# The first stage of an audio tower rebuilt: inputs loaded and split once, positions and bias as a matmul, the feed-forward's norm inside each tile

### What is the reference?

```python
# x (64, 202, 128); 24 patches of 16 rows at stride 8; everything fp32
patches = x[:, idx, :].reshape(B, 24, 16 * 128)
emb = einsum('bnf,fd->bnd', patches, W) + b + pos_embed[:, :24, :]   # (64, 24, 256)
# L0 attention: within one patch position, over the 64 batch entries
xn = layernorm(emb); s = softmax(xn @ xn.T / 16); h = emb + s @ xn
# L0 feed-forward: a binary tree of 8 x 255 nodes on layernorm(h)
logits = layernorm(h) @ W_in.T + b_in
h = h + (silu(logits) * path_mask(logits > 0)) @ W_out.T
# then, untouched by the change: windowed attention, grouped attention, a mixture of 8 experts
```

### What does the change do?

The inputs are laid out in 13 chunks of two patch rows, each loaded once and split once into a ring of seven places (one place repeats the first, so that a tile's 128 columns are always adjacent); the loads alternate between two raw buffers. The feed-forward's weights come in 8 pieces of 512 KB in two buffers, issued by the same queue as the inputs, one piece behind each chunk. Positions and bias are one more matmul that closes each tile's sum, with a matrix that picks the token. ScalarE copies the sum to SBUF, and VectorE normalises from PSUM. The norm ahead of the feed-forward is taken per tile, token-major (`stats_2`, `rstd_2`, `normal_2`), transposed by TensorE, and split into whole-length high and low parts; norm "B" and its products go out of the blocks. The loops over tiles and blocks are written out.

```diff
+        XR = STRIDE * RING * BATCH
+        wff_hi, wff_lo, xT_hi, xhA, xlA, xin, selR, wkA = here(
+            ("wff_hi", [P, WFF], F32R), ("wff_lo", [P, WFF], F32R), ("xt_hi_ffn", [P, KC, TOK], F32R),
+            ("xa_hi", [P, XR], F32R), ("xa_lo", [P, XR], F32R), ("x_raw", [P, 2, XCOLS], F32),
+            ("pick_token", [P, TOK], F32R), ("work_a", [P, 2800], F32))
...
+        def conversions(c):
+
+            return sum(2 if k < 2 else 2 if k % 3 == 0 and k < NTILE else 1 for k in range(c + 1))
+
+        def spots(c):
+
+            main, spare = (slice(2 * c % 6, 2 * c % 6 + 2), slice(0, 2)), (slice(6, 7), slice(0, 1))
+            return [main] * (c < NTILE) + [spare] * (c % 3 == 0 and c > 0)
...
-            def load_x(t, half):
-                cols = slice(half * XT // 2, (half + 1) * XT // 2)
-                sp.dma_start(xin[:, half, :], io["x"][bass.ds(t, 1), :, cols].rearrange("t p n -> (t p) n")).then_inc(x_in[half], 16)
-
-
+            def load_x(c):
+                at_least(sp, x_lo_ready, conversions(c - 2) if c > 1 else 0)
+                sp.dma_start(xin[:, c % 2, :], io["x"][c]).then_inc(x_in[c % 2], 16)
...
+            def load_piece(j):
+
+                if j == 0:
+                    sp.wait_ge(wtok_lo_ready, 4)
+                at_least(sp, wff_lo_ready, 2 * (j - 1))
+                part, at = ("win", j * PIECE) if j < PIECES // 2 else ("wout", (j - PIECES // 2) * PIECE)
+                src = io["win"].rearrange("p k n -> p (k n)") if part == "win" else io["wout"].rearrange("p c n -> p (c n)")
+                sp.dma_start(staged[:, j % 2, :], src[:, at:at + PIECE]).then_inc(wff_in[j % 2], 16)
+
+            load_wtok(0)
             for r in range(4):
-                sp.dma_start(staged[:, r * 1024:(r + 1) * 1024], io["wtok"][:, 4 * r:4 * r + 4, :].rearrange("p r f -> p (r f)")).then_inc(wtok_in[r], 16)
-                if r < 2:
-                    load_x(0, r)
+                load_half(r // 2, r % 2)
+                if r < 3:
+                    load_wtok(r + 1)
+            sp.dma_start(posraw, io["pos"]).then_inc(pos_in, 16)
             sp.dma_start(const[:], io["const"]).then_inc(const_in, 16)
+            load_x(2)
             sp.dma_start(constb32, io["constb"]).then_inc(const_in, 16)
             sp.dma_start(vecs[:], io["vecs"]).then_inc(const_in, 16)
             sp.dma_start(rbias[:], io["rb"]).then_inc(const_in, 16)
-            with sp.Fori(1, NTILE) as t:
-                for half in range(2):
-                    sp.wait_ge(x_lo_ready, 2 * t + half - 1)
-                    load_x(t, half)
+            load_x(3)
+            for c in range(4, NCHUNK):
+                load_x(c)
+                if c - 4 < PIECES:
+                    load_piece(c - 4)
...
-            pool.dma_start(posb[0:64, :, :], io["pos"][0:NPATCH:2, :].unsqueeze(0).to_broadcast([64, NTILE, DIM])).then_inc(pos_in, 16)
-            pool.dma_start(posb[64:128, :, :], io["pos"][1:NPATCH:2, :].unsqueeze(0).to_broadcast([64, NTILE, DIM])).then_inc(pos_in, 16)
-            pool.dma_start(brow, io["btok"].to_broadcast([P, DIM])).then_inc(pos_in, 16)
...
+            def rstd_2(i):
+                pool.wait_ge(var2_ready, i + 1)
+                ch.link(nc.gpsimd.tensor_tensor(var2, mv2[:, 1:2], const[:, C_EPS:C_EPS + 1], ALU.add))
+                nc.gpsimd.tensor_tensor(rs2, var2, const[:, C_HALF:C_HALF + 1], ALU.pow).then_inc(rstd2_ready, 1)
+
+            def split_low(j, half):
+                pool.wait_ge(wff_hi_ready, j + 1)
+                cols = slice(half * PIECE // 2, (half + 1) * PIECE // 2)
+                at = slice(j * PIECE + cols.start, j * PIECE + cols.stop)
+                nc.gpsimd.tensor_tensor(wff_lo[:, at], staged[:, j % 2, cols], wff_hi[:, at].bitcast(F32),
                                         ALU.subtract).then_inc(wff_lo_ready, 1)
...
+            rstd_a(0)
+            for i in range(NTILE):
+                j = i - SPLIT_AT - 1
+                if i < NTILE - 1:
+                    rstd_a(i + 1)
+                if 0 <= j < PIECES:
+                    split_low(j, 0)
+                rstd_2(i)
+                if 0 <= j < PIECES:
+                    split_low(j, 1)
...
+            def xa_low(c):
+                raw = xin[:, c % 2, :].rearrange("p (r q b) -> p r q b", r=STRIDE, q=2)
+                dve.wait_ge(x_hi_ready, conversions(c))
+                for to, of in spots(c):
+                    v.tensor_tensor(xlR[:, :, to, :], raw[:, :, of, :], xhR[:, :, to, :].bitcast(F32), ALU.subtract).then_inc(x_lo_ready, 1)
...
+            dve.wait_ge(pos_in, 16)
+            v.tensor_copy(selR[:].rearrange("p (n b) -> p n b", n=NPATCH), bc(posraw[:, DIM:], 2, BATCH))
+            dve.wait_ge(pos_hi_ready, 1)
+            v.tensor_tensor(stackR[32:64], posraw[32:64, 0:DIM], stackR[32:64].bitcast(F32), ALU.subtract).then_inc(pos_ready, 1)
+            xa_low(2)
...
+            def stats(i):
                 dve.wait_ge(hA_ready, i + 1)
-                ch.link(v.bn_stats(statA, hA[:, q, :]))
+                ch.link(v.bn_stats(statA, hA[:, i % 2, :]))
                 v.memset(idleA, 0.0)
                 v.bn_aggr(mvA, statA).then_inc(var_ready, 1)
+
+            def normal(i):
+
                 dve.wait_ge(rstdA_ready, i + 1)
-                v.tensor_scalar(xnA[:, q, :], hA[:, q, :], mvA[:, 0:1], rsA, ALU.subtract, ALU.mult).then_inc(xn_ready, 1)
+                v.tensor_scalar(xnA[:, i % 2, :], ps[:, i % 2, 0:DIM], mvA[:, 0:1], rsA, ALU.subtract, ALU.mult).then_inc(xn_ready, 1)
+
+            def stats_2(i):
+                dve.wait_ge(h2_ready, i + 1)
+                ch.link(v.bn_stats(stat2, h2A))
+                v.memset(idleA, 0.0)
+                v.bn_aggr(mv2, stat2).then_inc(var2_ready, 1)
+
+            def normal_2(i):
+                dve.wait_ge(rstd2_ready, i + 1)
+                v.tensor_scalar(xn2A, h2A, mv2[:, 0:1], rs2, ALU.subtract, ALU.mult).then_inc(xn2_ready, 1)
+
+            def xT_low(i):
+                dve.wait_ge(xT_hi_ready, i + 1)
+                at = slice(2 * i, 2 * i + 2)
+                v.tensor_tensor(by_patch(xT_lo)[:, :, at, :], ps[:, 7, 0:DIM].rearrange("p (c n b) -> p c n b", c=KC, n=2),
+                                by_patch(xT_hi)[:, :, at, :].bitcast(F32), ALU.subtract).then_inc(xT_lo_ready, 1)
...
+            def out_a(i):
                 dve.wait_ge(pvA_ps, i + 1)
                 ch.link(v.reciprocal(rinvA, sumA))
-                v.scalar_tensor_tensor(h2A, ps[:, 5, 0:DIM], rinvA, hA[:, q, :], ALU.mult, ALU.add).then_inc(h2_ready, 1)
-
-            embed(0, 0)
-            PER_A = 3
-
-            def tile_a(i, q, last=False):
+                at_least(dve, h2_ps, i)
+                v.scalar_tensor_tensor(h2A, ps[:, 5, 0:DIM], rinvA, hA[:, i % 2, :], ALU.mult, ALU.add).then_inc(h2_ready, 1)
+
+            stats(0)
+            normal(0)
+            for i in range(NTILE):
                 soft_a(i)
-                if not isinstance(i, int) or i < NTILE - 2:
-                    xa_low(i + 2, q)
-                if not last:
-                    embed(i + 1, 1 - q)
-                out_a(i, q)
-
-            for i in (0, 1):
-                tile_a(i, i)
-            with dve.Fori(1, NTILE // 2 - 1) as j:
-                ch.turn(j - 1, 2 * PER_A)
-                for q in range(2):
-                    tile_a(2 * j + q, q)
-            ch.end(NTILE // 2 - 2)
-            for i in (NTILE - 2, NTILE - 1):
-                tile_a(i, i % 2, last=i == NTILE - 1)
+                if i + 3 < NCHUNK:
+                    xa_low(i + 3)
+                if i < NTILE - 1:
+                    stats(i + 1)
+                out_a(i)
+                stats_2(i)
+                if i < NTILE - 1:
+                    normal(i + 1)
+                if i > 0:
+                    xT_low(i - 1)
+                normal_2(i)
+            xT_low(NTILE - 1)
...
-            def x_full(i):
-                cols = bass.ds(i * BLK, BLK)
-                dve.wait_ge(LN["B"]["done"], i + 1)
-                v.tensor_tensor(xB, dT[:, :, cols], bc(rstd[:, cols], 1, KC), ALU.mult).then_inc(FB["xf_ready"], 1)
-
-            def x_low(i):
-                dve.wait_ge(FB["xhi_ready"], i + 1)
-                v.tensor_tensor(xl[:], xB, xh[:].bitcast(F32), ALU.subtract).then_inc(FB["x_ready"], 1)
-
-            center("B", 0, 6)
-            invert("B", 0)
-            x_full(0)
-            x_low(0)
...
+            def xT_high(i):
+                act.wait_ge(xn2_ps, i + 1)
+                a_.activation(by_patch(xT_hi)[:, :, 2 * i:2 * i + 2, :], ps[:, 7, 0:DIM].rearrange("p (c n b) -> p c n b", c=KC, n=2),
+                              ACT.Copy).then_inc(xT_hi_ready, 1)
...
+            def xa_high(c):
+                raw = xin[:, c % 2, :].rearrange("p (r q b) -> p r q b", r=STRIDE, q=2)
+                act.wait_ge(x_in[c % 2], 16 * (c // 2))
+                at_least(act, tok_ps, c - 2)
+                for to, of in spots(c):
```

(261 more changed lines are left out.)

67 lines of the change are left out of this document (18 added, 49 removed).

### What does the profiler show before the change?

One profiled execution on the slowest core, in us unless ns is written; L12 is line 12 of the kernel. 1 busy time (PEld: TensorE's weight loads), 2 busy tenths in 40 slices (PEclk: granted clock), 3 DMA queues, 4 the chain that ended last, 5 costly groups with the idle time before them and its releaser, 6 DMA issues.

```text
span 840.5 us, 11441 instructions
## 1 busy us (share of the span) xinstructions
PE 701.7 (83%) x4067; PEld 603.5 (72%) x4067; DVE 530.7 (63%) x957; ACT 369.3 (44%) x728; POOL 279.0 (33%) x281
## 2 busy tenths in 40 slices
PE   3798874999999988999977899899898731799994
PEld 2788862898989966787864667477577531799994
DVE  2666663657575756688868682945818564477873
ACT  3244433556565546656651305143053310576652
POOL 1313131344353553331416260320601172034444
PEclk9899996899999999999989899999899955799998
DMA  9423494000000030000000000000010123616531
GB/s 271 178 91 112 175 300 88 1 0 2 1 0 0 1 117 11 1 1 0 0 1 0 1 1 1 0 1 0 19 56 2 50 114 98 253 59 237 191 140 63
DMA packets 27432, 55.40 MB, mean 66 GB/s; under 512 B 5010, under 2 KB 18850, under 8 KB 25858
## 3 DMA queue, kind: packets, MB, share of 16 engines
q1 hardware_dynamic: 23986, 39.02, 14.6%
q0 software_dynamic: 3408, 15.88, 5.2%
HBM read 40.71 MB, written 14.19 MB: 65 GB/s over the span
## 4 chain that ended last, share of the span: by engine, by line
PE 47%; issue 16%; DVE 15%; POOL 13%; DMA 4%; ACT 3%; POOLq 0%; DVEq 0%; ACTq 0%; SPq 0%
POOL a_lo L496 8%; PE ps L1506 7%; PE ps L1546 6%; PE ps L1490 5%; PE ps L1325 5%; PE ps L1327 5%; PE ps L1326 5%; PE ps L1466 4%; DMA work_a<-in_x 3%; PE ps L1475 3%; DVE work L802 2%; DVE work_a L648 2%; POOL work L516 1%; DVE xa_lo L623 1%; DVE wbig L818 1%
## 5 line engine op out<-in xcount | busy, mean ns | idle before, releaser
L516 POOL TENSOR_TENSOR work<-work 128x384 f32<-128x384 f32 x56 | 54.7, 999 | 160.3 <-DVE work L802 160.2
L496 POOL TENSOR_TENSOR a_lo<-work_b,a_hi 128x384 fp32r<-128x384 f32 x64 | 69.0, 1084 | 101.2 <-ACT a_hi L1129 101.1
L1325 PE MATMUL ps<-wtok_hi,xa_hi 128*128 128x256 f32 x192 | 62.0, 323 | 19.0 <-DVE xa_lo L623 12.5
L1506 PEld LDWEIGHTS ps<-wbig 128*128 128x128 f32 x512 | 62.9, 203 | 10.5 <-issue 9.0
L1506 PE MATMUL ps<-wbig 128*128 128x96 f32 x512 | 63.8, 287 | 7.5 <-DVE wbig L831 7.4
L1490 PEld LDWEIGHTS ps<-work 128*128 128x128 f32 x512 | 66.6, 203 | 2.4 <-issue 1.3
L1466 PE MATMUL ps<-work,w2q 128*128 128x384 f32 x160 | 58.0, 514 | 10.9 <-DVE work L802 7.1
L1490 PE MATMUL ps<-work 128*128 128x96 f32 x512 | 65.6, 284 | 0.0
L1141 ACT ACTIVATE work_b<-ps,vecs 128x384 f32<-128x384 f32 x64 | 37.2, 581 | 57.3 <-DVE work_b L744 28.5
L750 DVE TENSOR_TENSOR work_b<-work_b 128x384 f32<-128x384 f32 x60 | 36.1, 604 | 39.8 <-ACT work_b L1141 39.2
L802 DVE TENSOR_TENSOR work<-ps,const 128x384 f32<-128x384 f32 x112 | 54.0, 545 | 8.0 <-PE ps L1466 7.9
(11 more groups left out here) (223 smaller groups left out, 1891.4 us busy)
## 6 DMA issues: line engine op xcount, KB each, us to landing
work_a<-in_x SPq DMA_DIRECT2D x24, 384.0 KB, 3.6
xs<-rows SPq DMA_DIRECT2D x2, 3072.0 KB, 19.6
w_even<-in_wexp SPq DMA_DIRECT2D x4, 1024.0 KB, 6.1
w_even<-in_wexp SPq DMA_DIRECT2D x8, 512.0 KB, 5.0
w_odd<-in_wexp SPq DMA_DIRECT2D x4, 1024.0 KB, 5.6
rest_rows<-xs SPq DMA_DIRECT2D x8, 387.0 KB, 3.5
xs_rows<-xs SPq DMA_DIRECT2D x8, 384.0 KB, 4.1
rows<-in_wtok SPq DMA_DIRECT2D x4, 512.0 KB, 11.8
```

What stands on the lines that cost most here:

```text
L496: nc.gpsimd.tensor_tensor(al[:, c % 4, :], accB[:, c % 4, :], ah[:, c % 4, :].bitcast(F32), ALU.subtract).then_inc(FB["lo_ready"], 1)
L516: ins = nc.gpsimd.tensor_tensor(dst, by_batch(tC[:, p % 2, a, :]), by_batch(tC[:, p % 2, b, :]), op)
L1325: mm(dst, w[0], x[0], start=first, stop=False)
L1506: ins = mm(ps[:, 4 + 2 * n + hp, b * 96:(b + 1) * 96], vC[:, 4 * q + b, hp * P:(hp + 1) * P], src, start=True, stop=True)
```

### What were the times without the change?

| part | before |
|---|---|
| median of 3 runs | 845.2 us |
| the profiled execution's own span | 840.5 us |
| PE / DVE / ACT / POOL busy | 701.7 / 530.7 / 369.3 / 279.0 us |
| 0 to 10, 10 to 20, 20 to 30, 30 to 40 us: PE busy | 2.10, 3.73, 5.33, 8.82 us |
| 0 to 10, 10 to 20 us: DMA | 235, 292 GB/s |
| 40 to 80 us: PE, DVE, ACT, POOL busy | 36.58, 25.60, 17.75, 9.60 us |
| 130 to 146 us: PE, DVE busy, granted clock | 6.65, 5.32 us, 0.71 |
| 146 to 224 us, 224 to 302 us (two blocks each): PE busy | 75.10, 75.39 us |
| 142 to 146, 146 to 150 us: PE busy, granted clock | 0.00 us at 0.84, 3.11 us at 0.50 |
| TensorE's wait for the first x_lo of the feed-forward | 6.1 us, once; first matmul on x_lo at 147.3 us |

### What was predicted before the run?

TensorE was taken to set the tile stage's pace (8.64 us a tile), starved before and after it. 845 - 15 - 17 - 11 + 2 + 35 = 839 us; forecast 838 us, range 815 to 852.

### Did it help?

New time over old: 1.0036, so close to no change.

The changed kernel took 847.74 us (median of 20 runs, 846.01 to 853.26), the kernel before in the same session 844.79 us (20 runs). The ratio is 1.0036, 95% interval 1.0021 to 1.0050: 0.4% slower. The profiled execution's span is 845.1 us against 840.5; these two differ by 4.6 us, the medians by 3.0.

The account below looks back on a forecast made before the run.

Parts of the forecast that it names:

- the norm of block 0: After the last tile: replacement norm ends some 4 us after it instead of about 20, clock falls less; -17 us.
- the three norms taken out of the blocks: Inside the blocks: three norms leave TensorE's path, saving their variance and mean products, with the block boundaries; -11 us.
- The wait: Tiles 4 to 9: next chunk's load queues behind a piece awaiting GpSimd's half-split; 14.5 us per tile instead of 8.6, +35.
- +2 for more products per tile: Tile stage: two transposes and one matmul more per tile on TensorE; +2 us.
- Start: Before the first tile's softmax: inputs no longer wait behind other loads, so it runs near 24 us instead of 39; -15.
- the case that it ends slower: Tile stage: waits of 8 us per tile and granted clock at half in them give 856 us; slower 0.20.

### Why was the prediction wrong?

The forecast was 838 us, faster with 0.72; measured 0.4% slower. The range of 815 to 852 held the time, the direction did not. Two of its five terms were sized too large, both gains: the norm of block 0 (17 us forecast, 9.5 measured) and the three norms taken out of the blocks (11 forecast, 8.4 measured). The wait was 4 us longer than forecast, and a gain of about 4 us inside the tiles that the forecast did not have hid this.

**The main cause of the outcome** is a wait that the change makes by the order of its loads: the inputs of the next tile stand, in one queue, behind a weight piece whose load waits for GpSimd. With the two loads swapped and nothing else, the kernel took 808.7 us instead of 847.7, and the stage shrank from 127.8 to 88.4 us. So the wait costs 39 us, and what is left of the change makes the kernel 4.3% faster (0.9566 of the kernel before). That GpSimd's semaphore is what opens the load was shown a second way: with the order kept and both half-splits made before the norms, 809.7 us. That it is mostly waiting and not bytes was shown by cutting the held pieces to an eighth: still 837.3 us.

Point by point:

- *The wait: +35, with +2 for more products per tile.* Forecast was 14.5 us per tile instead of 8.6 for six tiles, from the half-splits, the landing and ScalarE's work. The chunks' loads started at 53.7, 69.0, 83.5, 98.6, 113.3 and 127.8 us, 14.8 us apart, and the stage grew by 37.4 us: the sum was right. That is in part luck. Without the wait the stage took 88.4 us, so the wait costs 39.4 us, and the rest of the change shortens the stage by 2.0 us (90.4 before) where it was to lengthen it by 2. Inside the 14.5 us the sizes were off against each other too. Landing behind the piece took 4.9 to 5.6 us from the chunk's own issue, 5.2 to 6.0 with the queue's 0.33 for it, where 6.1 was taken from a 1 MB load; a half-split took 1.28 us, not 1.0; and from the softmax's transpose to the end of the tile sum TensorE took 2.0 us, not 1.2, because of the lower clock: the tile sum's products in the chain followed each other at 0.21 us where before they took 0.12.

  The added products themselves cost what the forecast said: a tile without any split beside it took 7.5 us (36.34 to 43.84) where before it took 7.3 (43.72 to 51.05). What the forecast lacked is a gain in the other tiles. It had TensorE alone set their pace at 8.64 us, but in the kernel before, VectorE's normalisation is in the chain of waits with 2.09 us, and from 0 to 150 us TensorE waited for it seven times:

```profile
57.32 2.09 DVE work_a L648
59.46 0.44 PE ps L1352 x2
...
PE ps L1352 <- DVE work_a L648: 10.3, 7, 3.8
```

  In the changed kernel this normalisation reads PSUM and takes 0.51 us, and with the two loads swapped a tile takes 8.31 us. That all of the gain comes from there was not tested; the kernel before also has one load of inputs in its chain, at 89.73 us.
- *Start: -15.* Measured -15.1: the first softmax at 24.3 instead of 39.4 us. Here the rate of the DMA engines in the profile before and the bytes asked for were enough.
- *Norm of block 0: -17. This step failed.* Measured -9.5. The forecast let the new norm end some 4 us after the last tile instead of about 20, and gave 1 us more for a clock that falls less. Counted from the last tile's softmax transpose to the feed-forward's first product, the old norm took 17.1 us, not 20, and the new one takes 7.6, not 4. The chain says why: values, 1.23 us at the lower clock, output 0.49, statistics 0.43 and 0.19, GpSimd 0.75, then normalise, transpose, two copies. Values and output of the last tile are in this path too, and every handover is a semaphore; the forecast did not go through it step by step. With the wait removed the same stretch was again 7.6 us (112.7 to 120.3), so this is not a consequence of the wait. The drop of the clock was not avoided either: the feed-forward's first stretch runs at 0.58 of the full clock (160 to 164 us), as it did at 0.50 before (146 to 150 us), and from its first product to the first of the down projection it takes 8.5 us against 8.9.
- *Three norms out of the blocks: -11.* Measured -8.4 (158.5 to 150.1 us from the first product to the last down projection). This term was too large as well, and not for the products: the mean and variance products in this stretch were busy 17.4 us before and 8.8 after, 8.6 less, and TensorE's busy time in it fell by 8.2 us:

```profile
146.90:305.40 158.50, 153.57 (x820) 143.83 (x821) 100.92 (x155) 89.64 (x156) 69.04 (x64) 0.99 0.00 1
159.70:309.80 150.10, 145.39 (x797) 139.12 (x798) 87.94 (x140) 76.42 (x141) 68.14 (x64) 0.99 0.03 7
```

  (Stretch, its length, busy us of PE first; before, then changed.) What was missing is the rest of the 11 us, put down to the block boundaries: TensorE's idle time fell only from 4.9 to 4.7 us, and nearly all of it is its wait for GpSimd's low part of the activations, 4.9 us before and 4.7 after. That wait has nothing to do with the norms.
- *Sum.* With the measured -15.1, +37.4, -9.5, -8.4 and +0.2 the change costs 4.6 us between the profiled executions (3.0 between the medians); the forecast had a gain of 6. The balance of a gain of 33 us and a loss of 37 us is decided by terms that are each known to a few us only, and a chance of 0.72 for faster was too much for it. For the case that it ends slower the forecast named longer waits and a lower clock; it was the gains that fell short.

The Trainium skill ("DMA: Bandwidth & Descriptors", section "Anatomy of one DMA — SWDGE (gpsimd) path") states that a semaphore wait happens on the issuing sequencer before dispatch and that the DMA engines themselves do not wait. The section is about transfers issued from GpSimd; here SyncE issues them, and the trace agrees: the load queue's waits for GpSimd add up to 90.8 us while the DMA engines are busy 0.23 of the time from 55 to 95 us.

### What carries over to other kernels?

A wait in a load queue holds back every load behind it, so in each queue put first what is needed first, and ask of each wait in it what stands behind. When loads for the next step share a queue with a background transfer that waits on a slow engine, compare the time at which that engine gets there with the time at which the next step needs its data; a gap repeats every round. When a forecast is a small difference of large gains and losses, its direction is no surer than the worst of its terms, and a sum that comes out right can hide terms that were off against each other: the end of a stage, engine by engine to the next stage's first instruction, deserves the same care as the loop.

### What did the runs show of the hardware that was not expected?

VectorE's normalisation from SBUF takes as long as the GpSimd operation beside it. The same 128x256 operation over its twelve uses in the kernel with the two loads swapped (ns min, median, max), and what GpSimd ran:

```profile
L705 DVE TENSOR_SCALAR work_a<-work_a x12: 405/1356/1370, 28.7 to 117.3; 128x256 f32<-128x256 f32 x12
...
L513 POOL TENSOR_TENSOR wff_lo<-staged,wff_hi x15: 1272/1287/1305, 50.0 to 108.1; 128x512 fp32r<-128x512 f32 x15
```

In the four tiles in which GpSimd runs no half-split beside it, it takes 405 ns. In the other eight it starts just after GpSimd has begun a half-split (at 60.40 us in the chain below, when GpSimd's norm had ended at 60.37 and its half-split followed) and takes 1356 ns, about the half-split's 1287 and a little. Before the change, where GpSimd split 1024 columns at once in 1998 ns, it took about 2080 ns in seven tiles and about 410 in the five without a split beside it. The normalisation of the same shape that reads PSUM took 515 ns on average, 544 at most, also with a half-split running (58.58 to 59.09 us, within the one from 58.31 to 59.58). The Trainium skill ("SBUF — State Buffer", section "SBUF: two separate sides") calls the port pair that the two engines share an exclusive lock: a GpSimd operation, or a VectorE one of certain kinds, that starts first has it for the whole instruction, and the other waits. The trace agrees with a wait of this kind. That this normalisation is of such a kind no trace shows, and no run here took GpSimd's split away to prove it.

In the kernel with the two loads swapped this is part of what sets the pace. Its chain of waits from 56 to 67 us:

```profile
57.76 0.55 POOL work_a L502
58.31 1.27 POOL wff_lo L513
...
59.81 0.56 POOL work_a L507
60.40 1.37 DVE work_a L705
61.80 0.44 PE ps L1376 x2
...
66.07 0.55 POOL work_a L502
```

A tile takes 8.31 us (57.76 to 66.07), and the long normalisation is in its chain. With both half-splits ahead of the norms, a tile that did not wait for inputs took 7.5 us (its normalisations started at 51.60 and 59.12 us).

Two half-splits also cost more than a whole one: 2 x 1284 ns for 1024 columns against 1998 ns. GpSimd's time does not go by columns alone: 512 more of them added 714 ns to 1284.
